# Two heads' maxima in one reduction over a pair of PSUM banks, in the first and the fourth stage of a nine-stage transformer tower

## The diff under test

Each maxima request takes a pair of banks and holds the scores of heads h and h+1; one reduction with two outputs per partition replaces two. `ORDER` names the even heads only and has a new sequence. The splitting writes the second bf16 part by a subtraction straight from the maxima, and keeps the remainder in a tile of its own, so that one of its four instructions is no longer waited for. The spreading of the selector columns, three calls with four copies before, becomes ten calls with one copy each.

```diff
+        neg_left = sb("neg_left", [P, NT, 4])
...
+        SPREADS = [(0, 0, 4), (1, 0, 4), (1, 4, 8), (2, 0, 3), (2, 3, 6), (2, 6, 8), (3, 0, 4), (3, 4, 8), (3, 8, 12), (3, 12, 16)]
...
         ORDER = {
-            "tok": ("e0 m1 m2 e3 t m3 e2 m0 e1 w", "e0 m1 m2 e3 w m3 e2 o m0 e1", "e0 m1 m2 e3 s m3 e2 m0 e1 w", "e0 m1 m2 e3 w m3 e2 m0 e1"),
-            "l1": ("e0 m1 m2 e3 t m3 e2 m0 e1 w", "e0 m1 m2 e3 w m3 e2 o m0 e1", "c e0 m1 m2 e3 s m3 e2 m0 e1 w", "e0 m1 m2 e3 w m3 e2 m0 e1"),
+            "tok": ("e0 m0 e1 t e2 m2 e3 w", "e0 m0 e1 w e2 m2 o e3", "e0 m0 e1 s e2 m2 e3 w", "e0 m0 e1 w e2 m2 e3"),
+            "l1": ("e0 m0 e1 t e2 m2 e3 w", "e0 m0 e1 w e2 m2 o e3", "c e0 m0 e1 s e2 m2 e3 w", "e0 m0 e1 w e2 m2 e3"),
         }
...
-                    ps = pair.take_one(pe, st, i, "m", it, h)
-                    if i == 0:
-                        pe.matmul(ps, strip_q[strip(h), it * P:(it + 1) * P], strip_k[strip(h), :], start=True, stop=True)\
-                            .then_inc(*pair.fill(st, i, "m", it, h))
-                        return
-                    pe.matmul(ps, query(i, h, False)[:, it * P:(it + 1) * P], key(i, h), start=True, stop=True)\
-                        .then_inc(*pair.fill(st, i, "m", it, h))
+                    ps = pair.take(pe, st, i, "m", it, h)
+                    for k in (1, 0):
+                        o = ps[:, 512 * k:512 * k + 512]
+                        if i == 0:
+                            mm = pe.matmul(o, strip_q[strip(h + k), it * P:(it + 1) * P], strip_k[strip(h + k), :], start=True, stop=True)
+                        else:
+                            mm = pe.matmul(o, query(i, h + k, False)[:, it * P:(it + 1) * P], key(i, h + k), start=True, stop=True)
+                    mm.then_inc(*pair.fill(st, i, "m", it, h))
...
-                elif k == DOUBLINGS:
-                    copy(sel0[:, :, :].rearrange("p a (j d) -> p (a j) d", j=2), sel8s[:, 0:4].unsqueeze(2).broadcast_to([P, 4, 64]))
-                    copy(sel1[:, :, :], sel8s[:, :].unsqueeze(2).broadcast_to([P, 8, P]))
-                elif k == DOUBLINGS + 1:
-                    copy(sel2[:, :, :], sel8s[:, :].unsqueeze(2).broadcast_to([P, 8, HID]))
-                elif k == DOUBLINGS + 2:
-                    copy(sel3[:, :, :], sel16s[:, :].unsqueeze(2).broadcast_to([P, 16, P])).then_inc(*set_a.inc("sel"))
+                elif k - DOUBLINGS < len(SPREADS):
+                    which, a, b = SPREADS[k - DOUBLINGS]
+                    if which == 0:
+                        i = copy(sel0[:, :, :].rearrange("p a (j d) -> p (a j) d", j=2), sel8s[:, 0:4].unsqueeze(2).broadcast_to([P, 4, 64]))
+                    elif which == 3:
+                        i = copy(sel3[:, a:b, :], sel16s[:, a:b].unsqueeze(2).broadcast_to([P, b - a, P]))
+                    else:
+                        i = copy((sel1 if which == 1 else sel2)[:, a:b, :],
+                                 sel8s[:, a:b].unsqueeze(2).broadcast_to([P, b - a, P if which == 1 else HID]))
+                    if k - DOUBLINGS + 1 == len(SPREADS):
+                        i.then_inc(*set_a.inc("sel"))
...
-                    ps = pair.view_one(st, i, "m", it, h)
+                    ps = pair.view(st, i, "m", it, h)[:, :].rearrange("p (h k) -> p h k", h=2)
                     b = i % 2
-                    dve.tensor_reduce(neg_t[:, b, it, h:h + 1], ps, AX.X, ALU.max, negate=True).then_inc(*pair.free(st, i, "m", it, h))
+                    dve.tensor_reduce(neg_t[:, b, it, h:h + 2], ps, AX.X, ALU.max, negate=True).then_inc(*pair.free(st, i, "m", it, h))
                     if it == NT - 1 and h == last(st, "m", it):
 
-                        for c in range(4):
+                        for c in (0, 2):
                             dve.wait_ge(*pair.read(st, i, "m", it, c))
...
+                        left = neg_left[:, :, :].rearrange("p t (m j) -> p t m j", m=2)
                         step(dve.tensor_copy(parts[0], neg))
-                        step(dve.tensor_tensor(neg, neg, parts[0], ALU.subtract))
-                        step(dve.tensor_copy(parts[1], neg))
-                        finish(dve, dve.tensor_tensor(parts[2], neg, parts[1], ALU.subtract), maxima_ready, st, i)
+                        dve.tensor_tensor(parts[1], neg, parts[0], ALU.subtract)
+                        step(dve.tensor_tensor(left, neg, parts[0], ALU.subtract))
+                        finish(dve, dve.tensor_tensor(parts[2], left, parts[1], ALU.subtract), maxima_ready, st, i)
```

## The program it belongs to

```python
# tok: called twice, for (x_origin, x_emap) and (x_origin, x_lbp), and the results added
dots = jnp.einsum('bhid,bhjd->bhij', q, k) * scale
attn = jax.nn.softmax(dots, axis=-1)
out = jnp.einsum('bhij,bhjd->bhid', attn, v)
...
# l1
attn = jnp.einsum('bhnd,bhmd->bhnm', q, k) * scale
attn = attn - diag_mask
attn = jax.nn.softmax(attn / temperature[0], axis=-1)
out = jnp.einsum('bhnm,bhmd->bhnd', attn, v)
...
h = _L0_tok_ref(x, ...)
h = h + _L0_attn_ref(_layernorm(h, axis=-1), ...)   # "sparse", uses the selectors and a kernel by doubling
h = h + _L0_ffn_ref(_layernorm(h, axis=-1), ...)
h = h + _L1_attn_ref(_layernorm(h, axis=-1), ...)   # "l1"
```

## The kernel as it stood

| | us |
|---|---|
| median of 3 runs (lowest to highest) | 591.73 (591.51 to 591.88) |
| the profiled execution | 591.83 |
| its span on the slowest core (core 7) | 590.0 |
| spans of the 8 cores | 583.5 to 590.0 |
| busy in the span: TensorE matmul / VectorE / ScalarE / GpSimd | 509.6 / 408.9 / 282.3 / 72.3 |

### One profiled run, no edit

One profiled execution on the slowest core, in us unless ns is written; L12 is line 12 of the kernel. 1 busy time (PEld: TensorE's weight loads), 2 busy tenths in 40 slices (PEclk: granted clock), 3 DMA queues, 4 the chain that ended last, 5 costly groups with the idle time before them and its releaser, 6 DMA issues.

```text
span 590.0 us, 8567 instructions; the slowest of 8 cores (583.5 to 590.0 us)
## 1 busy us (share of the span) xinstructions
PE 509.6 (86%) x2999; PEld 213.2 (36%) x2999; DVE 408.9 (69%) x1144; ACT 282.3 (48%) x648; POOL 72.3 (12%) x78
## 2 busy tenths in 40 slices
PE   8999989996889997898998789787778799887993
PEld 4433322332445442353222333334555332354221
DVE  7798889986669472369997347744555987657466
ACT  2788797776141414231677362610663442453640
POOL 6133000000250410060000000220000000100001
PEclk9979989999999986896999889987789999997997
DMA  8644767500000000035000000000000000000000
GB/s 211 165 117 107 209 75 87 110 13 2 0 1 2 1 1 1 1 87 127 1 2 1 1 1 0 1 1 1 2 0 2 1 1 0 1 1 1 0 1 18
DMA packets 21686, 19.97 MB, mean 34 GB/s; under 512 B 8811, under 2 KB 20843, under 8 KB 21259
## 3 DMA queue, kind: packets, MB, share of 16 engines
q1 hardware_dynamic: 21643, 19.42, 15.3%
HBM read 12.90 MB, written 6.51 MB: 33 GB/s over the span
## 4 chain that ended last, share of the span: by engine, by line
PE 41%; DVE 21%; ACT 9%; issue 3%; POOL 2%; DVEq 0%; POOLq 0%; ACTq 0%
PE pair L508 7%; DVE neg_t L2167 5%; PE pair L640 3%; PE pair L522 3%; PE heads_bank L1161 2%; ACT prob_t L1500 2%; PE heads_bank L1283 2%; PE pair L1071 2%; PE heads_bank L1165 2%; ACT arena L1704 2%; PE heads_bank L1188 2%; POOL stat L1780 1%; PE pair L1026 1%; PE pair L886 1%; ACT arena L1318 1%
## 5 line engine op out<-in xcount | busy, mean ns | idle before, releaser
L2167 DVE TENSOR_REDUCE neg_t<-pair 128x1 f32<-128x512 f32 x164 | 104.3, 684 | 7.2 <-PE pair L791 3.9
L1427 ACT ACTIVATE prob_t<-pair 128x512 f32<-128x512 f32 x165 | 90.2, 606 | 31.5 <-PE pair L810 30.3
L1780 POOL TENSOR_TENSOR stat<-stat,minus_half 128x4 f32<-128x4 f32 (+1 forms) x24 | 27.1, 1129 | 449.4 <-DVE stat L2083 378.2
L640 PE MATMUL pair<-zeros_t 128*128 128x512 bf16 x262 | 65.0, 399 | 1.1 <-DVE rows L2278 0.7
L2349 DVE TENSOR_TENSOR arena<-arena,pair 128x1024 f32<-128x1024 f32 (+1 forms) x38 | 44.5, 1190 | 27.5 <-PE pair L1071 26.4
L508 PE MATMUL pair<-xt,w_parts 64*128 64x512 f32 (+2 forms) x204 | 55.4, 654 | 9.3 <-ACT arena L1644 3.9
L810 PE MATMUL pair<-q_t,arena 64*128 64x512 bf16 x165 | 52.3, 387 | 3.8 <-DVE neg_t L2167 1.5
L822 PE MATMUL heads_bank<-prob_t,arena 128*9 128x512 f32 x384 | 51.1, 604 | 4.0 <-ACT prob_t L1427 4.0
L791 PE MATMUL pair<-arena 64*128 64x512 bf16 x137 | 43.1, 395 | 2.5 <-ACT prob_t L1427 1.6
L1318 ACT ACTIVATE xt<-pair 128x256 f32<-128x256 f32 x18 | 6.9, 384 | 70.0 <-PE pair L679 69.8
L640 PEld LDWEIGHTS pair<-zeros_t 128*128 128x128 bf16 x262 | 24.9, 101 | 32.0 <-issue 6.3
(11 more groups left out here) (404 smaller groups left out, 914.7 us busy)
## 6 DMA issues: line engine op xcount, KB each, us to landing
arena<-spread_rows SPq DMA_DIRECT2D x20, 192.0 KB, 3.7
skew<-kern SPq DMA_DIRECT2D x1, 2264.0 KB, 27.2
w_parts<-in_split SPq DMA_DIRECT2D x2, 1024.0 KB, 8.3
whole<-in_whole SPq DMA_DIRECT2D x1, 1866.5 KB, 10.3
spread_rows<-ahead SPq DMA_DIRECT2D x14, 128.0 KB, 2.6
scan_t<-skew SPq DMA_DIRECT2D x1, 1224.0 KB, 9.4
spread_rows<-ahead SPq DMA_DIRECT2D x6, 192.0 KB, 3.3
w_parts<-in_split SPq DMA_DIRECT2D x1, 960.0 KB, 10.7
```

Of the source, the lines that this page charges most:

```text
L640: pe.matmul(bank[:, 0:512], zeros_t[:, 0:P], zeros_t[:, :], start=True, stop=True)
L1427: act.activation(pb, pair.view_one(st, i, "e", jt, h), ACT.Exp).then_inc(*pair.free(st, i, "e", jt, h))
L1780: finish(pool, pool.tensor_tensor(L.stat[:, 3, a:b], L.stat[:, 2, a:b], minus_half[:, a:b], ALU.pow), rstd_ready, st, L.n, tag)
L2167: dve.tensor_reduce(neg_t[:, b, it, h:h + 1], ps, AX.X, ALU.max, negate=True).then_inc(*pair.free(st, i, "m", it, h))
```

## Measured

Slower: a run takes 2.3% more time than it did.

The changed kernel takes 605.38 us (median of 4 runs, 603.66 to 606.31) against 591.81 us (591.51 to 591.91) before: ratio 1.0232, 95% interval 1.0208 to 1.0257. It is 13.6 us slower. The profiled execution took 603.66 us; its spans are 596.8 to 601.9 us, on core 7 601.9 against 590.0 us.

A forecast was written before the change was run, and what follows sets the result against it. The prediction took VectorE as the bound in both attention stretches. A 14 us ceiling of gain less 8 us of stalls left 6 us, so it forecast 586.0 us, between 577.5 and 593.5.

The forecast's parts named there:

- the gain of 14 us: In both attention stretches, the ceiling of the gain: 13.5 us from merged reductions, under 1 us from splitting, selectors about nothing.
- the stalls of 8 us: In the attentions, VectorE idles where a weighing delays filling the next pair: 0.17 us per tile over 48 tiles.
- That VectorE sets the pace: In both attention stretches, VectorE is the bound: busy 19.4 of 20 us, with 62.2% of a chain of waits on maxima.
- The gain of 13.5 us: On VectorE, 96 reductions of 1024 columns replace 192 of 512: 1.226 instead of 1.366 us per pair of heads.
- a stall of 0.4 us per tile: Strongest opposing case, in the attention tiles: unhidden stalls lose 19 us against 14 gained, giving 597 us; slower had chance 0.18.
- The selectors at "about nothing": On ScalarE, ten selector pieces replace longer copies where it has idle time: worth about nothing.
- the splitting at under 1 us: On VectorE, splitting keeps four instructions of about 0.2 us and loses one wait: under 1 us in 12 units.

## Looking back

### Why the prediction of a gain was wrong

**The main cause.** Merging two heads' maxima over a pair of banks starves VectorE. With the merging alone undone and all else of the change kept, the kernel took 588.1 us, against 605.4 with it and 591.8 before. In the two attention stretches VectorE's idle time rose from 11.1 to 27.0 us, while it had only 5.3 us less work to do. Two terms of the predicted sum failed: the gain of 14 us was too large and the stalls of 8 us too small.

**Most of the loss comes at the full clock.** Ten units of the two attentions can be timed from one splitting to the next. On core 0 eight of them stood at a granted clock of 1.00 throughout, with the merging and with it undone: 113.3 against 104.9 us. That is 8.4 us of the 11.2 us by which the ten grew. The other two units, at a lower clock for part of their time, make up the rest.

**That VectorE sets the pace: right before the change, and no longer after it.** The prediction took VectorE as the bound and asked what the change takes from it. Before, the chain of waits in `l1` lay 62% on the maxima. Afterwards it goes from a read pair through the exponential's scores (0.39 us), a weighing (0.98), scores (0.32) and the filling of the next pair (0.22): 1.91 us, against about 1.2 us that VectorE has queued; only VectorE's other work of a unit covers the difference, where there is any. An engine that is busy 19.4 of 20 us is a bound only as long as its input is queued, and the change took the queue away.

**The gain of 13.5 us: too large.** It was worked out from durations, 1.226 us for a merged reduction in place of 1.366 us for two, times 96. But reductions that follow one another overlap. Timeline of VectorE, six singles before and four pairs after:

```profile
119.14 3.75 DVE L2167 TENSOR_REDUCE neg_t<-pair 128x1 f32<-128x512 f32 x6
```

```profile
275.76 4.63 DVE L2174 TENSOR_REDUCE neg_t<-pair 128x2 f32<-128x1024 f32 x4 [0.17 <-PE pair L792]
```

Two singles take 2 x 3.75 / 6 = 1.25 us and a pair 4.63 / 4 = 1.16 us, so a pair can gain 0.09 us, 96 of them 9 us, if the pairs follow one another. Most did not, as VectorE waited between them. The reductions' busy time, overlaps counted once, over `tok` and `l1`, first before, then after (the line's busy us, then clock and DMA):

```profile
15.00:150.00 135.00, 80.17 (x128) 0.95 0.48 96
230.00:345.00 115.00, 39.95 (x64) 0.89 0.12 28
```

```profile
15.00:150.00 135.00, 77.03 (x64) 0.96 0.45 96
230.00:345.00 115.00, 38.35 (x32) 0.87 0.12 28
```

They went from 120.1 to 115.4 us, 4.7 us less, a third of the term. All of VectorE's work in the two stretches, with the shorter splitting, fell by 5.3 us. Six reductions of 0.684 us took 3.75 instead of 4.10 us: durations added up overstate what merging gains. The section "The DRAIN you can't avoid" of the Trainium skill's "VectorE: DVE Perf Modes" has the next operation start only when the pipe of the last is empty, and adds that one that is not held starts earlier. The trace shows the second case here.

**The stalls of 8 us: the mechanism was named, its size was half.** The prediction described the weighing between the wait for a pair and the next filling, and estimated 0.17 us per tile, 8 us in all. VectorE's idle time grew by 15.9 us, 0.33 us for each of the 48 tiles. The prediction let VectorE's other work hide more of the stalls than it did. It also priced a stall of 0.4 us per tile, near the measured one, but set it against the full gain of 14 us, came to 597 us, and took it for the unlikely case.

**How scarce the banks are was not costed.** Single reductions with one of the seven banks left out took 599.4 us instead of 588.1, 11 us for one bank, some 3 us of it in one unit at a lower clock. Pairs free to begin at any bank took 600.2 us instead of 605.4, so the alignment costs about 5 us. A reading that fits both, though neither run shows it by itself: what counts is how much scored work lies ready for VectorE at the moment when TensorE has to wait for a bank. With the merged pairs that is one item.

**The weighing's part** is shown where TensorE ran at its full clock. The last unit of `tok` took 13.18 us in the changed kernel, 12.01 us with three of four weighings cut to 32 of 512 columns, and 12.03 us with the merging undone. The kernel so cut was no faster in all (605 to 608 us), as TensorE was granted its lower clock more often (0.877 to 0.912 on average, against 0.922 to 0.941), and the same unit took 13.4 us at 0.87. The cut takes the length of the weighing away and not its place: with the weighing moved ahead of the scores before it, the kernel took 612.7 us or more, as TensorE then waited for ScalarE's exponentials. So an order of entries that keeps the merged pairs and loses nothing was not found.

**The selectors at "about nothing" and the splitting at under 1 us: together too little.** Without the pairs, the rest of the change gained 3 us (588.1 against 591.8, ratio 0.9949, interval 0.9918 to 0.9980). Which of the new sequence, the splitting and the ten pieces gained it was not tried.

**The sum** was 14 - 8 = 6 us faster. In the stretches themselves it was 5.3 us less work against 15.9 us more waiting, 10.6 us slower; with 1.3 us outside them, that is the 11.9 us by which the slowest core's span grew. The predicted range ended at 593.5 us, and the chance of a slower kernel, 0.18, was set too low for a mechanism whose loss and gain were of one size.

### What to carry to other kernels

Before merging two reads of PSUM into one, count how many items the reader has ready when the writer waits, and compare that time with everything that the writer does, in its order, between the bank coming free and the next filling: 1.2 us against 1.9 us decided this case, not the 0.05 us that each merged reduction saved. Take the gain of merging from the spacing of back-to-back instructions in the timeline, not from their durations. A ring of banks can be tried by leaving one out: where that costs 11 us, a change that holds banks longer or skips one needs a price of its own in the sum. And when work left out lowers the granted clock, compare units at the same clock, as here 12.0 with 13.2 us, and not the totals, 605 to 608 with 605 us.

### What the runs showed of the hardware

Two things had not been expected. Reductions of 512 PSUM columns, each 0.684 us long, follow one another every 0.625 us. And the clock came back later: at the start of `l1` on core 7 TensorE's granted clock was 0.50 for 10.2 us before the change and for 13.7 us after it, and in the kernel with pairs it fell again, as these stretches of the changed kernel show.

```profile
276.00:282.00 6.00, 6.00 (x18) 1.43 (x15) 5.72 (x11) 0.23 (x1) 0.00 (x0) 0.50 0.49 94
282.00:288.00 6.00, 4.10 (x25) 1.49 (x24) 5.90 (x8) 2.98 (x6) 0.00 (x0) 0.78 0.00 0
288.00:294.00 6.00, 6.00 (x28) 0.61 (x25) 3.14 (x4) 2.68 (x6) 0.00 (x0) 0.54 0.00 0
294.00:300.00 6.00, 5.49 (x35) 1.78 (x34) 5.54 (x11) 3.53 (x8) 0.00 (x0) 1.00 0.00 0
```

Ahead of the second fall, from 282 to 288 us, TensorE was busy 4.10 of 6 us, while VectorE worked through three reductions in a row. At the lower level a weighing took 1.82 instead of 0.98 us, and VectorE fell to 3.14 busy of 6 us. From 288 to 294 us all eight cores of the changed kernel stood at 0.50 to 0.76, and all eight cores of the kernel before, and of the one with the merging undone, at 1.00. A stall and the clock may so feed each other, but which brings on the other was not tested: before the change the clock was back at 1.00 from 276 us on and stayed there, though TensorE was busy only 3.88 of the next 6 us. The section "The HAM clock gate (the "warmup" mystery)" of the Trainium skill's "TensorE: Matmul & The Clock Gate" has two levels, 1.2 and 2.4 GHz, and gives the lower one to an idle engine. The traces show the two levels, as 0.50 and 1.00; an idle engine does not explain the stretch from 276 to 282 us, which stood at 0.50 with TensorE recorded as busy throughout.
